# LN1's variance aggregation issued behind the first attention normalisation of the next turn

**Profile.** How to read it: one execution, slowest core, us unless ns; L and a number is a source line. 1 busy time by engine, 2 the same in 40 slices (tenths; PEclk the granted TensorE clock), 3 DMA queues, 4 the chain that set the end, 5 groups by cost and what they waited for, 6 DMA issues and landing times.

```text
span 487.8 us, 11418 instructions; the slowest of 8 cores (480.5 to 487.8 us)
## 1 busy us (share of the span) xinstructions
PE 460.8 (94%) x3856; PEld 219.6 (45%) x3856; DVE 387.6 (79%) x618; ACT 319.6 (66%) x402; POOL 186.3 (38%) x119
## 2 busy tenths in 40 slices
PE   1599999999999999999999999999999999899994
PEld 1444544444444444444444444444444444344542
DVE  0174578688887988788888888788887888999885
ACT  2126866566776767667666677676676777677843
POOL 8000134343334324433343334423432333678650
PEclk9889999999999999999999999999999999999998
DMA  8999985545674556646664565556542445356433
GB/s 174 126 171 170 206 207 109 109 115 125 151 152 104 134 134 148 139 104 152 152 141 99 133 149 141 142 109 153 122 123 84 130 129 131 84 136 170 138 81 131
DMA packets 82809, 65.95 MB, mean 135 GB/s; under 512 B 67776, under 2 KB 68288, under 8 KB 82752
## 3 DMA queue, kind: packets, MB, share of 16 engines
q1 hardware_dynamic: 76416, 52.74, 42.1%
q0 software_dynamic: 6336, 12.47, 17.9%
HBM read 44.63 MB, written 16.78 MB: 126 GB/s over the span
## 4 chain that ended last, share of the span: by engine, by line
PE 82%; DVE 6%; DMA 5%; issue 4%; POOL 1%; ACT 1%; DVEq 0%; ACTq 0%; POOLq 0%; SPq 0%
PE pW L441 23%; PE pW L529 19%; PE pW L515 13%; PE pW L472 9%; PE pS L451 9%; DMA wq_sb<-wq 4%; PE pW L426 2%; PE pW L431 2%; PE pW L489 2%; DVE st L833 1%; DVE xr L828 1%; POOL x L381 1%; DMA x1T<-x 1%; DVE xb L828 1%; DVE EX L805 1%
## 5 line engine op out<-in xcount | busy, mean ns | idle before, releaser
L672 ACT ACTIVATE EX<-pS,shift 128x2048 bf16<-128x2048 f32 x96 | 188.5, 1964 | 57.8 <-PE pS L451 57.8
L441 PE MATMUL pW<-XT,wq_sb 128*128 128x512 bf16 x512 | 122.9, 386 | 2.6 <-DMA wq_sb<-wq 2.6
L389 POOL TENSOR_TENSOR xb<-x,beta_b 128x1024 f32<-128x1024 bf16 x32 | 69.3, 2165 | 135.7 <-DVE x L910 126.8
L397 POOL TENSOR_TENSOR xr<-xr,bo_b 128x1024 f32<-128x1024 f32 x32 | 75.4, 2357 | 117.1 <-DVE EX L805 99.4
L529 PE MATMUL pW<-wo_sb,attnT 128*128 128x512 bf16 x496 | 116.5, 380 | 0.0
L659 ACT ACTIVATE QT<-pW,bq_sb 128x512 bf16<-128x512 f32 x64 | 44.0, 687 | 60.9 <-PE pW L441 59.4
L805 DVE TENSOR_TENSOR EX<-EX,mask_s 128x2048 bf16<-128x2048 bf16 x64 | 79.7, 1246 | 4.3 <-ACT EX L672 4.0
L880 DVE TENSOR_TENSOR xb<-pW,xb 128x1024 f32<-128x1024 f32 x48 | 58.8, 1224 | 17.6 <-PE pW L515 11.2
L529 PEld LDWEIGHTS pW<-wo_sb,attnT 128*128 128x128 bf16 x496 | 45.3, 98 | 58.8 <-issue 11.9
L441 PEld LDWEIGHTS pW<-XT,wq_sb 128*128 128x128 bf16 x512 | 46.8, 99 | 53.0 <-issue 7.9
L472 PEld LDWEIGHTS pW<-VB,EX 128*128 128x128 bf16 x1512 | 50.0, 97 | 27.3 <-issue 26.3
(11 more groups left out here) (88 smaller groups left out, 381.3 us busy)
## 6 DMA issues: line engine op xcount, KB each, us to landing
xr<-x SPq DMA_DIRECT2D x32, 512.0 KB, 4.3
y<-xb SPq DMA_DIRECT2D x31, 512.0 KB, 3.3
XT<-xt POOLq DMA_DIRECT2D x30, 256.0 KB, 5.4
wq_sb<-wq POOLq DMA_DIRECT2D x8, 256.0 KB, 23.0
wo_sb<-wo POOLq DMA_DIRECT2D x4, 512.0 KB, 37.2
xb<-xt SPq DMA_DIRECT2D x2, 512.0 KB, 8.1
xb<-wk SPq DMA_DIRECT2D x1, 512.0 KB, 4.3
bo_b<-bo SPq DMA_DIRECT2D x1, 512.0 KB, 8.7
```

Source lines behind the costliest of these rows:

```text
L389: gp.tensor_tensor(xb[:, r1 % 4 * D:(r1 % 4 + 1) * D], x1[:, r1 % 2 * D:(r1 % 2 + 1) * D], beta_b, ALU.add).then_inc(gp_b, 1)
L397: gp.tensor_tensor(xr[:, o % 4 * D:(o % 4 + 1) * D], xr[:, o % 4 * D:(o % 4 + 1) * D], bo_b, ALU.add).then_inc(gp_r, 1)
L441: i = pe.matmul(p, wq_sb[:, t * 1024 + c * 128:t * 1024 + (c + 1) * 128], rhs_x(g, c), start=c == 0, stop=c == 7)
L672: act.activation(EX[:, e0:e0 + 2048], pS, AF.Exp, bias=shift).then_inc(act_e, 1)
```

**Starting point.**

| what | value |
|---|---|
| measured time, median of 3 | 489.1 us (488.9 to 490.55) |
| span of the profiled execution, slowest core | 487.8 us |
| PE busy | 460.8 us (94%) |
| DVE busy | 387.6 us (79%) |
| ACT busy | 319.6 us (66%) |
| POOL busy | 186.3 us (38%) |
| PE busy from 128 to 289 us | 161.00 of 161.00 us |
| chain that ended last | PE 82%, DVE 6%, DMA 5% |
| one turn without a K projection (224.73 to 238.14 us) | 13.41 us |
| first projection's start to `av(p, 1)`'s start in the turns at 233, 246 and 288 us | 1.80, 1.74, 1.81 us |

**Task.**

```python
def reference(x, ...):                       # x: (16, 2048, 1024)
    q, k, v = x @ Wq + bq, x @ Wk + bk, x @ Wv + bv   # 16 heads of 64, 2 kv heads
    # every row attends to the 256 keys around it
    scores = einsum('bgrsd,bgswd->bgrsw', q, k_win)
    probs  = softmax(scores)
    att    = einsum('bgrsw,bgswd->bgrsd', probs, v_win) @ Wo + bo
    x = layernorm(x + att)                   # LN1
    out_real = x_real @ W_real.T - x_imag @ W_imag.T
    out_imag = x_real @ W_imag.T + x_imag @ W_real.T
    return layernorm(x + concat(out_real, out_imag))  # LN2
```

**Change tried.** In turns 4 to 26 the aggregation of LN1's statistics is not issued at the turn's end, but in the next turn (5 to 27) behind `norm(p, 0)`: 23 aggregations in all. The instructions and their number stay the same, as does the order of all the others. Turn 27 aggregates one tile behind `norm(p, 0)` and its own at its end.

```diff
-            def o_stats(p, half):
+            def o_stats(p, half, later=False):
                 if half == 0 and p >= 1:
                     v.wait_ge(dve_v1, p)
                 i = stats(("O", 2 * p + half), xr, p % 4, half, st1)
                 if half == 1:
                     i.then_inc(dve_st, 1)
-                    v.wait_ge(dve_st, stat_count(1, p))
-                    aggregate(st1, mv1, p, dve_v1)
+                    if not later:
+                        o_aggregate(p)
+
+            def o_aggregate(p):
+                v.wait_ge(dve_st, stat_count(1, p))
+                aggregate(st1, mv1, p, dve_v1)
...
                 if p >= 0:
                     norm(p, 0)
+                if 5 <= s < Q_END:
+                    o_aggregate(s - 3)
...
                     if o >= 0:
                         o_residual(o, 1)
-                        o_stats(o, 1)
+                        o_stats(o, 1, later=4 <= s < Q_END - 1)
```

**Estimate beforehand.** The prediction took TensorE to bound turns 5 to 27, with a hidden stall before the second attention product. Removing it, 23 turns x 0.06 us = 1.4 us, gave 487.7 us, range 485.8 to 489.4.

**Outcome.** Run time stayed within half a per cent, down by 0.35%.

| what | before | after |
|---|---|---|
| measured time, median of 18 runs each | 488.96 us | 487.18 us |
| ratio after/before, 95% interval | | 0.9965 (0.9954 to 0.9975) |
| span of the profiled execution, slowest core | 487.8 us | 485.0 us |
| steady stretch: first score of turn 5 to the second group of scores of turn 28, mean of 8 cores (range) | 320.76 us (320.73 to 320.79) | 318.80 us (318.77 to 318.85) |
| from there to the last instruction, mean of 8 cores | 72.08 us | 72.11 us |

The account below looks back on a forecast made before the run.

Parts of the forecast that it names:

- The stall of about 0.06 us a turn: Before the second attention product, TensorE waits for PSUM banks the first normalisation empties: 0.01 to 0.08 us a turn.
- The normalisation ends 0.2 to 0.3 us earlier: Moving the aggregation from before the first normalisation ends it that much earlier, removing all the stall; the rest is slack.
- 23 turns x 0.06 us = 1.4 us, at most 1.8: Total gain in turns 5 to 27 from removing TensorE's stall before the second attention product; maximum 23 x 0.08 us.
- Most of the cost ahead of the normalisation is the instruction: Ahead of the first normalisation, the aggregation takes 0.21 us and waiting for the statistics about 0.1 us.
- The later Ln does no harm: Aggregation about 1.0 us later, ScalarE's Ln about 0.4 us; the reciprocal deviation still comes over a microsecond early.
- The feared 491.2 us: Later Ln delays ScalarE's Q copies and exponentials; TensorE waits 0.15 us in 23 turns, 3.5 us less 1.4 gained.

**Why the prediction was right.**

**The main cause of the measured outcome: TensorE's second attention product, `av(p, 1)`, waited for the PSUM banks that VectorE's first normalisation, `norm(p, 0)`, empties, and the change ended that wait in 22 of the 23 turns and shortened it in the other.** The steady stretch, from turn 5 into turn 28, went from 320.76 to 318.80 us, alike on every core to 0.1 us: 1.96 us less. The measured time went from 488.96 to 487.18 us (ratio 0.9965, 0.9954 to 0.9975). From the start of the projection in front of the second attention product to that product there were 1.80 us before in an ordinary turn and 1.73 us after, as long as the projection's 8 matmuls take alone.

- *The stall of about 0.06 us a turn, hidden under a TensorE that looks full:* right. The kernel before, timeline of another ordinary turn, core 2:

```profile
287.88 0.90 PE L472 MATMUL pW<-VB,EX 128*128 128x65 bf16 x24
...
288.62 1.89 PE L441 MATMUL pW<-XT,wq_sb 128*128 128x512 bf16 x8
289.11 0.21 DVE L836 BATCH_NORM_AGGREGATE mv<-st 128x2 f32<-128x12 f32 x1
289.24 0.18 DVE L813 RECIPROCAL Rrec<-pW 128x8 f32<-128x8 f32 x1
289.59 0.69 DVE L818 TENSOR_TENSOR attn<-pW,Rrec 128x512 bf16<-128x512 f32 x1 [0.17 <-DVE Rrec L813]
...
290.43 0.89 PE L472 MATMUL pW<-VB,EX 128*128 128x65 bf16 x24
```

  The product ends at 290.28 us and the second attention product starts at 290.43. That distance, 0.147 us to within 0.002, is found in all of the 23 turns before, on all cores. In the turns at 190 and 246 us (12 and 16) the projection itself started 0.06 us late, so little was left to wait for; they gave 0.02 and 0.01 us.

- *The normalisation ends 0.2 to 0.3 us earlier and more than the stall is free:* right. It ended 0.30 us earlier, 0.08 of which was needed; 0.22 us is slack. Put the other way, the second attention product is late by what the normalisation's end lies over 2.32 us after the first attention product's start. The ends and losses of an ordinary turn in five kernels: 2.10 us (after), no loss; 2.17 us (one aggregation of constants in front again), no loss; 2.37 us (the wait for the statistics alone in front again), 0.05 us; 2.40 us (before), 0.08 us; 2.50 us (before, with a second aggregation), 0.18 us. The stretches were 318.80, 318.73, 319.90, 320.76 and 322.65 us. The same extra instruction cost nothing on one side of this threshold of 2.32 us and 1.89 us on the other, which no account by VectorE's busy time gives.

- *23 turns x 0.06 us = 1.4 us, at most 1.8:* a little small. 21 turns lost 1.45 us together, 0.07 each, but two turns that the prediction had not looked at gave 0.51 us more. In turn 6 the normalisation had been 0.12 us later than usual (0.21 us gained), and in turn 22 it had been 0.35 us later (0.30 us gained, 0.13 us of stall is left there). Both follow from a hole of 0.35 us in VectorE's stream, in turn 22 right at the normalisation, in turn 5 ahead of turn 6. Three turns read out of 23 missed both.

- *Most of the cost ahead of the normalisation is the instruction:* this split, 0.21 us of aggregation against about 0.1 us of waiting, was the wrong way round. The instruction alone moved the product's end by 0.07 us, since the next one starts before it ends; the wait for the fresh statistics alone moved it by 0.27 us. In front of the normalisation together they are 0.30 us, less than the sum of the two. The wait costs because without it the next instruction starts 0.08 us ahead of the end of the statistics, and with it 0.18 us behind that end. The Trainium skill, page "VectorE: DVE Perf Modes", section "The DRAIN you can't avoid", says of a chain of copies that a semaphore behind each "costs nothing extra". Here, where an independent instruction is held up by a wait for the one in front of it, this does not carry over: with the wait put back alone the normalisation's reciprocal starts 1.30 us after the first attention product instead of 1.04 us. The measurement decides.

- *The later Ln does no harm:* right. The aggregation came 0.8 us later, not 1.0, and ScalarE's Ln 0.22 us later, not 0.4. With the aggregation put behind the next mask product as well, Ln came 1.42 us later still and the stretch was 318.82 against 318.80 us. The feared 491.2 us could not come this way.

The profile's table of TensorE's waits before names this normalisation only twice, 2.1 us in all, and shows TensorE busy 54.00 of 54.00 us in the middle. The Trainium skill, page "Perfetto Trace Analysis", section "Identifying the Most-Contended Engine", calls matmul busy time a bad measure of how close a kernel is to its bound, since matmuls are pipelined and look smaller in the trace. The traces agree that it is a bad measure, 54.00 of 54.00 us before and after and 0.08 us less for the same turn, though here the row looks too full and not too empty.

One kernel stays partly unexplained. With the wait put back alone the time was 490.71 us, slower than before (ratio 1.0055), with a shorter steady stretch. All of the loss lay behind the start of turn 28, where TensorE waited up to 3.0 us for a transpose of x1 and on four of the eight cores then ran at a granted clock of 0.50 for 3.4 to 6.8 us. The transpose was issued 0.06 us later than before and took up to 5.2 us to land instead of up to 3.5 us; what slowed it was not isolated.

**What to carry to other kernels.**

Where one engine looks full, measure the distance between the starts of its groups and compare it with the same group where nothing is waited for; a start that in every turn comes the same 0.147 us behind another engine's end marks a wait, whatever the busy time says. Put what no one needs soon, and above all a wait for a result just made on the same engine, behind the instruction that frees the buffer; gains stop once the buffer is free before the waiting engine gets there anyway, so moving more brings nothing. Look at every turn before multiplying one by their number.

**What the runs showed of the hardware.**

- A wait on VectorE for its own result just written cost more than a small instruction: put back one at a time ahead of the normalisation, 0.27 us of delay against 0.07 us.
- A PSUM bank that is not free holds back the weight load too. The second attention product's first weight load started 0.03 us ahead of its matmul when it had waited for the bank, and 0.21 us ahead when it had not. The Trainium skill, page "TensorE: Matmul & The Clock Gate", section "Step-by-step: what each phase is for", says that weight loads are pulled ahead of running matmuls; the 0.21 us agree.
- VectorE's stream has holes of about 0.35 us at fixed places, and they explain the odd turns. In the kernel before, one lies between the two sums into `xb` at the end of turn 5 (an ordinary turn has 0.17 us there), and turn 6 is late; with the aggregation of constants added, neither is so:

```profile
102.38 1.23 DVE L880 TENSOR_TENSOR xb<-pW,xb 128x1024 f32<-128x1024 f32 x1 [0.53 <-POOL xb L389]
...
104.15 1.23 DVE L880 TENSOR_TENSOR xb<-pW,xb 128x1024 f32<-128x1024 f32 x1 [0.55 <-DVE xb L880]
```

  In turn 22 it lies between the aggregation and the reciprocal; in the kernel after, whose instructions are ordered otherwise, between the reciprocal and the product:

```profile
329.20 0.19 DVE L813 RECIPROCAL Rrec<-pW 128x8 f32<-128x8 f32 x1
329.92 0.69 DVE L818 TENSOR_TENSOR attn<-pW,Rrec 128x512 bf16<-128x512 f32 x1 [0.52 <-DVE Rrec L813]
```

  Counted over all of VectorE's records, its semaphore waits included, the holes of the steady stretch come at records 188, 443, 699 and 955 before and at 188, 443, 699 and 956 after, 256 apart and the same on all 8 cores. With the aggregation of constants added to the kernel after, one more instruction and one more wait a turn, they come at 699 and 1211, which puts the first of them into the normalisation of turn 16; with the wait for the statistics put back, at 572 and 956. All distances are multiples of 128 records to within one or two, so the holes belong to places of the instruction stream and not to a time. Their cause was not tested.
- With the wait for the statistics put back, TensorE (core 3) waited 3.0 us for a transpose, and behind that the granted clock was 0.50 (1.2 GHz) for 6.8 us; the group of four FFN matmuls behind it took 1.86 us, against 1.03 us at the full clock.
